# Single-round fp32 attention values and GpSimd layer-norm scaling in a fused cross-attention and expert-FFN kernel

**Profile.** The page is one execution under the profiler, slowest core; times in us unless marked ns, Lnnn a source line. Parts: engine busy times, 40 slices in busy tenths (PEclk is TensorE's granted clock), DMA queues, the critical chain, the costliest instruction groups (busy, mean ns, idle before and its releaser), DMA issues.

```text
span 251.9 us, 4477 instructions
## 1 busy us (share of the span) xinstructions
PE 204.2 (81%) x1500; PEld 134.6 (53%) x1500; DVE 181.5 (72%) x510; ACT 133.5 (53%) x266; POOL 86.0 (34%) x111
## 2 busy tenths in 40 slices
PE   0755866667998779995569699986999999999993
PEld 0644654546676467764557355543455545554551
DVE  4799999986699998889888945895454545444651
ACT  8888899755899786764117312820323232333221
POOL 2646679950798987776122100000000000000000
PEclk9997699977799975557557999997999999999999
DMA  7931051340050000000000000000010001000101
GB/s 215 351 121 42 4 83 27 60 85 5 5 84 6 3 5 0 4 0 3 0 0 3 0 3 0 0 0 0 0 46 0 0 0 42 0 3 0 33 9 42
DMA packets 24581, 8.07 MB, mean 32 GB/s; under 512 B 17712, under 2 KB 24016, under 8 KB 24560
## 3 DMA queue, kind: packets, MB, share of 16 engines
q1 hardware_dynamic: 24560, 7.80, 12.5%
HBM read 4.58 MB, written 1.05 MB: 22 GB/s over the span
## 4 chain that ended last, share of the span: by engine, by line
PE 45%; DVE 35%; issue 8%; POOL 6%; DMA 3%; SPq 1%; ACT 1%; POOLq 0%; DVEq 0%
PE ps L1167 13%; DVE mx L749 6%; PE ps L1105 5%; PE ps L1107 5%; PE ps L1106 5%; DVE yt L767 4%; PE ps L1146 4%; DVE x2n L785 3%; POOL rs L426 3%; PE ps L1029 3%; DMA cs<-in_ctx 2%; DVE U L891 1%; DVE G L900 1%; DMA QM<-mneg 1%; DVE Vh L726 1%
## 5 line engine op out<-in xcount | busy, mean ns | idle before, releaser
L621 ACT ACTIVATE sil<-ps,pb 128x512 f32<-128x512 f32 x36 | 24.7, 687 | 68.0 <-PE ps L1107 65.4
L891 DVE SCALAR_TENSOR_TENSOR U<-ps,pb,sil 128x512 f32<-128x512 f32 x32 | 24.0, 750 | 37.8 <-ACT sil L621 37.8
L1167 PE MATMUL ps<-G,w2s 128*128 128x512 f32 x72 | 40.6, 651 | 0.0
L471 POOL TENSOR_TENSOR shared<-shared 128x1024 f16<-128x1024 f32 x16 | 34.0, 2130 | 14.3 <-ACT shared L586 14.2
L749 DVE TENSOR_REDUCE mx<-ps 128x8 f32<-128x512 f32 x32 | 20.9, 688 | 5.4 <-PE ps L1003 5.1
L1105 PE MATMUL ps<-x2h,w1h 128*128 128x512 f32 x36 | 24.5, 681 | 0.0
L900 DVE TENSOR_TENSOR G<-ps,U 128x512 f32<-128x512 f32 x32 | 22.1, 691 | 1.2
L578 ACT ACTIVATE shared<-ps 128x512 f32<-128x512 f32 x32 | 17.9, 594 | 6.4 <-PE ps L1029 5.8
L974 PE MATMUL ps<-pa,xcT 128*128 128x128 f32 x32 | 8.5, 355 | 10.8 <-DVE Vl L738 10.6
L586 ACT CAST shared<-shared 128x1024 f16<-128x1024 f32 x16 | 16.7, 1045 | 0.5
L1146 PE MATMUL ps<-cT,sel 32*128 32x512 f16 x32 | 12.5, 391 | 5.5 <-DVE G L900 5.5
(11 more groups left out here) (134 smaller groups left out, 510.5 us busy)
## 6 DMA issues: line engine op xcount, KB each, us to landing
QM<-stq SPq DMA_DIRECT2D x16, 128.0 KB, 2.7
shared<-in_w SPq DMA_DIRECT2D x2, 576.0 KB, 6.3
xs<-in_x SPq DMA_DIRECT2D x4, 256.0 KB, 6.3
cs<-in_ctx SPq DMA_DIRECT2D x4, 256.0 KB, 5.1
out<-ob SPq DMA_DIRECT2D x4, 256.0 KB, 2.3
w2s<-in_w SPq DMA_DIRECT2D x1, 576.0 KB, 7.9
pa<-in_a SPq DMA_DIRECT2D x1, 512.0 KB, 5.2
QM<-mneg SPq DMA_DIRECT2D x16, 4.0 KB, 1.8
```

What stands on the lines that cost most here:

```text
L471: g_.tensor_tensor(Pl[:, i % 2], P32[:, i % 2], Ph[:, i % RP], ALU.subtract).then_inc(pl_ready, 1)
L621: a_.activation(sil[:, u % 2], bank(pair_of(u)[0]), ACT.Silu, bias=pb[:, B_B1 + j:B_B1 + j + 1]) \
L891: v_.scalar_tensor_tensor(out=dst, in0=bank(pair_of(u)[0] + 1), scalar=pb[:, B_B3 + j:B_B3 + j + 1], in1=sil[:, u % 2], op0=ALU.add, op1=A ...
L1167: t_.matmul(bank(6 + n % 2), w2s[:, P * j:P * j + P], G32[:, u % 4], start=j == JE, stop=j == JE - 1).then_inc(Y_part, 1)
```

**Timings so far.**

| what | value |
|---|---|
| median of 3 runs | 254.95 us (253.53 to 256.28) |
| the profiled execution | 253.68 us, span 251.9 us |
| mean granted TensorE clock | 0.876 of full speed |
| busy: PE, PEld, DVE, ACT, POOL | 81%, 53%, 72%, 53%, 34% |
| DVE in 40 slices | 4799999986699998889888945895454545444651 |
| ACT in 40 slices | 8888899755899786764117312820323232333221 |
| POOL in 40 slices | 2646679950798987776122100000000000000000 |
| PEclk in 40 slices | 9997699977799975557557999997999999999999 |
| L785 DVE x2n (second norm) x16 | 15.8 us busy, 990 ns each |
| L471 POOL Pl x16 | 34.0 us busy, 2130 ns each |
| L586 ACT Ph x16 | 16.7 us busy, 1045 ns each |

**Reference program.**

```python
x = x + _L0_xattn_ref(_layernorm(x), ctx_1024, ctx_1024, Wq, Wk, Wv, Wo)
x = x + _L0_ffn_ref(_layernorm(x), gate_w, gate_b, We1, ..., bs3)

# in _L0_xattn_ref, after the projections and the rotation:
scores = jnp.einsum('bhqd,bhkd->bhqk', q, k) * scale
attn = jax.nn.softmax(scores, axis=-1)
y = jnp.einsum('bhqk,bhkd->bhqd', attn, v)

def _layernorm(x, axis=-1, eps=1e-05):
    m = jnp.mean(x, axis=axis, keepdims=True)
    v = jnp.var(x, axis=axis, keepdims=True)
    return (x - m) / jnp.sqrt(v + eps)
```

**Modification.** P32 (the exponentials) and V stay fp32, and one fp32 matmul per head pair takes the place of three fp16 ones. ScalarE's copy to Ph, GpSimd's Pl and VectorE's Vl go away; exponentials are kept in three buffers instead of two. `norm` and `norm2` move from VectorE to GpSimd, the second one step later, and the transpose of its result and the copies of it go one step later too. The zeroing of V is one fp32 instruction over 4608 columns in place of two of 2304 32-bit words.

```diff
-    "turn_stacks": 6, "turn_x2": 30, "turn_m": 16, "logits": 33,
+    "turn_stacks": 6, "turn_x2": 31, "turn_m": 16, "logits": 33,
...
-    "store_y": 48, "hi_probs": 23, "store_x1": 27, "store_yT": 26, "store_x2": 30, "store_stacks": 7,
+    "store_y": 48, "store_x1": 27, "store_yT": 26, "store_x2": 31, "store_stacks": 7,
...
-        Vh = sb("Vh", [P, T, NP, VB], F16)
-        Vl = sb("Vl", [P, T, NP, VB], F16)
+        V = sb("V", [P, T, NP, VB])
...
+        P32 = shared[:, 0:1024 * RP].rearrange("p (s m) -> p s m", s=RP)
...
# gpsimd
-            def lo_probs(i):
-                pool.wait_ge(ph_ready, i + 1)
-                if i >= 2:
-                    pool.wait_ge(pv_done, i - 1)
-                g_.tensor_tensor(Pl[:, i % 2], P32[:, i % 2], Ph[:, i % RP], ALU.subtract).then_inc(pl_ready, 1)
...
+            def norm(i):
+                pool.wait_ge(rstds, i // TG + 1)
+                if i >= 2:
+                    pool.wait_ge(T_done, i - 1)
+                g_.tensor_scalar(xh[:, i % 2], xs[:, i], mv[:, i, 0:1], rstd[:, i:i + 1],
+                                 ALU.subtract, ALU.mult).then_inc(xh_ready, 1)
+            def norm2(i):
+                pool.wait_ge(rstd2_ready, i + 1)
+                if i >= RB:
+                    pool.wait_ge(xT_done, i - RB + 1)
+                g_.tensor_scalar(x2n[:, i % RB], xs[:, i], mv[:, i, 0:1], rstd[:, i:i + 1],
+                                 ALU.subtract, ALU.mult).then_inc(x2n_ready, 1)
...
# scalar
-            a_.memzero(Vh[:].rearrange("p t n w -> p (t n w)").bitcast(F32)).then_inc(vh_zero, 1)
-            a_.memzero(Vl[:].rearrange("p t n w -> p (t n w)").bitcast(F32)).then_inc(vl_zero, 1)
+            a_.memzero(V[:].rearrange("p t n w -> p (t n w)")).then_inc(vh_zero, 1)
...
-            def hi_probs(i):
-                for hb in range(2):
-                    act.wait_ge(exp_ready[hb], i + 1)
                 if i >= RP:
                     act.wait_ge(pv_done, i - RP + 1)
-                a_.copy(Ph[:, i % RP], P32[:, i % 2]).then_inc(ph_ready, 1)
+                a_.activation(P32[:, i % RP, 512 * hb:512 * hb + 512], bank(hb), ACT.Exp).then_inc(exp_ready[hb], 1)
...
# vector: norm, norm2 and lo_values removed
-                    v_.tensor_tensor(lo[:, :, b, :, 0:D], src, hi[:, :, b, :, 0:D], ALU.subtract) \
-                      .then_inc(vl_ready, 1)
...
# tensor
-                    t_.matmul(o, Ph[:, i % RP, c], Vh[:, i, n], start=True, stop=False)
-                    t_.matmul(o, Ph[:, i % RP, c], Vl[:, i, n], start=False, stop=False)
-                    last = t_.matmul(o, Pl[:, i % 2, c], Vh[:, i, n], start=False, stop=True)
+                    last = t_.matmul(o, P32[:, i % RP, c], V[:, i, n], start=True, stop=True)
```

More of the change, by code:

```diff
@@ L62 @@
     "turn_tile": 1, "project": 2, "turn_y": 26, "turn_out": 49, "turn_c": 42, "project_out": 27,
-    "turn_stacks": 6, "turn_x2": 30, "turn_m": 16, "logits": 33,
+    "turn_stacks": 6, "turn_x2": 31, "turn_m": 16, "logits": 33,
     "silu": 43, "negate_m": 17, "store_turned": 1, "exp_logits": 35, "exps1": 23, "exps0": 23,
-    "store_y": 48, "hi_probs": 23, "store_x1": 27, "store_yT": 26, "store_x2": 30, "store_stacks": 7,
+    "store_y": 48, "store_x1": 27, "store_yT": 26, "store_x2": 31, "store_stacks": 7,
     "weights_hi": 10, "hi_parts": 4, "zero_qm": 0, "store_cT": 42,
-    "route2": 36, "norm": 0, "rotate": 3, "find_max": 16, "divide": 25, "route4": 37, "norm2": 29,
-    "hi_values": 3, "nstats": 2, "route3": 36, "gated": 43, "route1": 35, "lo_values": 3, "residual": 49,
+    "route2": 36, "norm": 0, "rotate": 3, "find_max": 16, "divide": 25, "route4": 37, "norm2": 30,
+    "hi_values": 3, "nstats": 2, "route3": 36, "gated": 43, "route1": 35, "residual": 49,
     "read_logits": 33, "route0": 34, "stats2": 27, "route5": 37,
-    "lo_probs": 26, "add_rotated": 3, "lo_parts": 5, "lo_x2": 33, "deviation2": 30, "dev": 2,
+    "add_rotated": 3, "lo_parts": 5, "lo_x2": 33, "deviation2": 30, "dev": 2,
     "weights_lo": 12,
@@ L112, in program @@
         x2f = sb("x2f", [P, RB, P])
-        shared = sb("shared", [P, max(3 * J * P + K_N, 3072 + 512 * RP)])
+        shared = sb("shared", [P, max(3 * J * P + K_N, 1024 * RP)])
         pk = shared[0:2 * E, 3 * J * P:3 * J * P + K_N]
         wraw = [shared[:, n * J * P:(n + 1) * J * P] for n in range(2)]
-        P32 = shared[:, 0:2048].rearrange("p (s m) -> p s m", s=2)
-        Ph = shared[:, 2048:2048 + 512 * RP].bitcast(F16).rearrange("p (s m) -> p s m", s=RP)
-        Pl = shared[:, 2048 + 512 * RP:3072 + 512 * RP].bitcast(F16).rearrange("p (s m) -> p s m", s=2)
+        P32 = shared[:, 0:1024 * RP].rearrange("p (s m) -> p s m", s=RP)
         stk = sb("stk", [P, G, NS, TG * P], F16)
@@ L178, in program @@
         vh_zero = sem("vh_zero")
-        vl_zero = sem("vl_zero")
         consts = sem("consts")
@@ L194, in program @@
         vh_ready = sem("vh_ready")
-        vl_ready = sem("vl_ready")
         stackT_done = sem("stackT_done")
@@ L206, in program @@
         exp_ready = [sem(f"exp_ready{n}") for n in range(2)]
-        ph_ready = sem("ph_ready")
-        pl_ready = sem("pl_ready")
         pv_done = sem("pv_done")
@@ L451, in _ @@
                     pool.wait_ge(vh_zero, 1 + b)
-                ones = Vh[S * b:S * b + S].rearrange("p t n (b h w) -> p (t n) b h w", b=BT, w=VW)
+                ones = V[S * b:S * b + S].rearrange("p t n (b h w) -> p (t n) b h w", b=BT, w=VW)
                 g_.memset(ones[:, :, b, :, D], 1.0).then_inc(vh_zero, 1)
@@ L484, in lo_x2 @@
                   .then_inc(x2l_ready, 1)
+            def norm(i):
[10 more added lines that the diff above has]
+                                 ALU.subtract, ALU.mult).then_inc(x2n_ready, 1)
             for s in range(STEPS):
-                for i in tile_at(s, "lo_probs"):
-                    lo_probs(i)
+                for i in tile_at(s, "norm"):
+                    norm(i)
                 for i in tile_at(s, "add_rotated"):
@@ L496, in _ @@
                     deviation2(i)
+                for i in tile_at(s, "norm2"):
+                    norm2(i)
                 for g in next_group_at(s, "dev"):
@@ L575, in exps @@
                     act.wait_ge(wl_ready, 4)
-                if i >= 2:
-                    act.wait_ge(pl_ready, i - 1)
-                a_.activation(P32[:, i % 2, 512 * hb:512 * hb + 512], bank(hb), ACT.Exp).then_inc(exp_ready[hb], 1)
-            def hi_probs(i):
-                for hb in range(2):
-                    act.wait_ge(exp_ready[hb], i + 1)
                 if i >= RP:
                     act.wait_ge(pv_done, i - RP + 1)
-                a_.copy(Ph[:, i % RP], P32[:, i % 2]).then_inc(ph_ready, 1)
+                a_.activation(P32[:, i % RP, 512 * hb:512 * hb + 512], bank(hb), ACT.Exp).then_inc(exp_ready[hb], 1)
             def store_yT(i):
@@ L656, in _ @@
                     store_y(n)
-                for i in tile_at(s, "hi_probs"):
-                    hi_probs(i)
                 for i in tile_at(s, "store_x1"):
@@ L694, in norm_stats @@
                 v_.tensor_scalar(v, v, EPS, None, ALU.add).then_inc(aggrs, TG)
[L696 to L702, removed]
             def rotate(i):
@@ L724, in hi_values @@
                     src = bank(2 + i % 2)[rows, 2 * C:3 * C].rearrange("p (n h w) -> p n h w", h=2, w=D)
-                    dst = Vh[rows, i].rearrange("p n (b h w) -> p n b h w", b=BT, w=VW)
+                    dst = V[rows, i].rearrange("p n (b h w) -> p n b h w", b=BT, w=VW)
                     v_.tensor_copy(dst[:, :, b, :, 0:D], src).then_inc(vh_ready, 1)
[L728 to L737, removed]
-                    v_.tensor_tensor(lo[:, :, b, :, 0:D], src, hi[:, :, b, :, 0:D], ALU.subtract) \
-                      .then_inc(vl_ready, 1)
             def find_max(t):
@@ L778, in stats2 @@
                 v_.tensor_scalar(mv[:, i, 1:2], mv[:, i, 1:2], EPS, None, ALU.add).then_inc(ag2, 1)
[L780 to L786, removed]
             def read_logits(g):
@@ L916, in _ @@
                     route(r, 2)
-                for i in tile_at(s, "norm"):
-                    norm(i)
                 for i in tile_at(s, "rotate"):
@@ L926, in _ @@
                     route(r, 4)
-                for i in tile_at(s, "norm2"):
-                    norm2(i)
                 for i in tile_at(s, "hi_values"):
@@ L938, in _ @@
                     route(r, 1)
-                for i in tile_at(s, "lo_values"):
-                    lo_values(i)
                 for n in chunk_at(s, "residual"):
@@ L972, in project @@
                     pe.wait_ge(rot_done, 2 * (i - 1))
-                    pe.wait_ge(vl_ready, BT * (i - 1))
+                    pe.wait_ge(vh_ready, BT * (i - 1))
                 t_.matmul(bank(2 + i % 2)[:, 0:C], xcT[:, i % 2, 0:P], wq, start=True, stop=True)
@@ L1034, in values @@
             def values(i):
-                pe.wait_ge(pl_ready, i + 1)
+                for hb in range(2):
```

(3 more changed lines are left out.)

**Effect.** Run time went up by 5.2%.

The changed kernel takes 268.2 us (267.2 to 269.0) against 254.7 us before: a ratio of 1.052, with a 95% interval of 1.046 to 1.059. The profiled execution has a span of 266.2 us against 251.9 us, 14.3 us more.

A forecast was written before the change was run, and what follows sets the result against it. It took ScalarE as 80 to 90% busy in the projections, TensorE as the limit from about 94 to 115 us and VectorE in the routing; -4 + 1 + 11 + 3 - 3 = +8 us gave 263 us, range 247 to 276 us.

The forecast's parts named there:

- strongest objection: Value matmuls: a 36-column fp32 record takes about half the assumed time (0.11 us at the low clock); kernel at 249 us.
- The price of an fp32 matmul: Value tiles at the low clock: eight fp32 matmuls take 8 x 0.43 = 3.4 us, 2.6 us more than before.
- The six tiles at the low clock: Value tiles where TensorE is the limit: up to 2.6 us more each, less some vanishing waits, +11 us.
- The ten tiles before: Six to eight full-clock value tiles: about half the excess, mostly hidden by VectorE's 2.5 to 3.5 us a tile, +3 us.
- The routing: Routing, taken as bound by VectorE: the missing second norm gives back 3 us.
- The projections: Projections: VectorE's relief gives -4 us as ScalarE keeps its work; first norm queuing behind GpSimd's memsets costs +1 us.

**Why the prediction was right, and where its terms were off.**

The main cause of the slowdown is TensorE's fp32 matmuls of softmax numerators by values. An fp32 matmul with 128 weight columns and 36 moving ones leaves two records of about 0.11 us at the full clock and 0.22 us at the low one; the fp16 matmuls that it replaces follow one another every 0.025 us and 0.030 us at these two levels. Per tile of 128 tokens, the eight fp32 matmuls take 1.79 us (full clock) or 3.56 us (low clock), where 24 fp16 ones took about 0.6 and 0.84 us. In the changed kernel with fp16 numerators and values in the one round, which leaves out the low parts, the time was 244.9 us (one run) instead of 268.2 us. With fp32r in place of fp32, one record a matmul, it was 259.8 us.

The prediction was 263 us, 8 us more than before; the measured median is 13.5 us more. Its mechanism is the one that the runs show. Its range, 247 to 276 us, was wide enough to hold its strongest objection too, so that the time fell inside says little by itself. The span grew by 14.3 us, 6.3 us more than the sum, and the points below say where.

Point by point:

- **The price of an fp32 matmul.** The prediction took it from a 128-column fp32 matmul (0.43 us in two records) and argued, from a 16-column fp32r one that still took 0.21 us in its one record, that fewer columns would not shorten it; it foresaw 3.4 us a tile at the low clock. Measured: 3.56 us, and one with 128 columns still takes 0.43 us in the trace after. That was right, and the strongest objection, records of half that length and a kernel at 249 us, was wrong.
- **The six tiles at the low clock.** Foreseen +11 us, measured +12.2 us from the first value matmul of tile 11 to the last of tile 16. Right. TensorE was already the limit in most of it (19.97 us busy of 21.10 from 93.9 to 115 us), so most of the 6 x 2.72 = 16.3 us of longer value blocks went through to the end. About 4 us did not: before, TensorE still waited for VectorE in places there, the longest time 3.89 us, ahead of 121.3 us.
- **The ten tiles before.** Foreseen +3 us for six to eight tiles; there were ten, and they took +5.3 us, with 0.9 us more ahead of the first values. This is one term that was mis-sized: the prediction expected VectorE's 2.5 to 3.5 us a tile to hide most of the excess. But TensorE's own sum passed it: a tile at the full clock takes 3.7 us in the trace after (83.05 - 79.31 = 3.74 us from values to values), with the maxima, scores and projections beside the 1.79 us. In the last of the ten, from 90 to 102.7 us, a tile takes up to 4.8 us, and there the chain also waits for VectorE's division behind the values.
- **The routing.** Foreseen -3 us for the second norm gone from VectorE, measured -0.9 us behind the last values. The other mis-sized term: behind the last values GpSimd makes no Pl any more, and the four second norms that the chain before has there took 0.34 or 0.35 us each, 1.4 us together, and not the 0.99 us of the average. The part of the routing beside the last value tiles, where TensorE was the limit, could buy nothing.
- **The projections.** Foreseen -4 us for the Vl pieces and the first norm gone from VectorE and +1 us for that norm waiting behind GpSimd's memsets, -3 us in all; measured -3.3 us to the first scores. The sum is right by luck. With the norms put back on VectorE in the changed kernel the first scores start at 54.7 us, 6.1 us earlier than before the change, and with them on GpSimd at 57.5 us. So the fp32 values, with Vl given up, were worth 6.1 us there, and moving the first norm, counted as part of a gain, took 2.8 us back (in the kernel before, the same move brought the first scores from 60.8 to 60.4 us). VectorE fell from 18.61 us busy of 20 between 20 and 40 us to 10.13 us, while ScalarE stood at 20.00 of 20.00 with the norm on either engine, and GpSimd at 20.00 with it and at 16.35 without it.
- **The norms on GpSimd.** They are not the cause of the loss. Moved alone in the kernel before they gave 252.6 us (ratio 0.991). Moved back to VectorE in the changed kernel they gave 273.2 us (1.072), 5 us more than the changed kernel, but this is no gain from the work that VectorE gave up: between 60 and 80 us that kernel was granted 0.50 of the clock and the changed one 0.90, and its first three value tiles took 18.5 us instead of 10.7 us. These 7.8 us are more than the difference of the spans, 5.8 us. Outside them, the move of the norms costs the changed kernel 2.0 us.

The windows of the changed kernel show both limits, the projections and the low-clock stretch (busy us of PE, PEld, DVE, ACT, POOL; clock):

```profile
20.00:40.00 20.00, 12.94 (x94) 8.68 (x95) 10.13 (x38) 20.00 (x44) 20.00 (x32) 0.92 0.21 41
...
110.00:120.00 10.00, 9.87 (x50) 9.02 (x50) 2.13 (x10) 2.18 (x7) 2.07 (x4) 0.50 0.00 0
```

On the 0.11 us a record: the Trainium skill, page "TensorE: Matmul & The Clock Gate", section "LDWEIGHTS (loading the stationary operand)", puts a load of 128 columns at 128 / 1.2 = 107 ns, and its section on Fast Weight Load says that the fast path is off for fp32. At the full clock the trace agrees with both: 1.79 us / 16 = 112 ns a record, against 25 ns from one fp16 matmul to the next. The page gives the load time without the clock; here a record took twice as long, 222 ns, at 1.2 GHz, and the measurement decides. No run here takes the load apart from the rest of a record; what the traces show is that 36 moving columns cost as much as 128.

What stays open is why the clock fell where it did. The changed kernel was granted 0.50 from 60 to 64 us and 1.00 from there until about 101 us, with TensorE busy 15.90 us of the first 16. With the norms back on VectorE, or with fp32r values, TensorE was at 0.50 or 0.51 from 60 to 80 us, and in the first of these two it was busy without a break (20.00 us of 20). No run here separates what makes the difference.

**What to carry to other kernels.**

Fewer matmuls are not less TensorE time. With 128 weight columns, an fp32 matmul of 36 moving ones cost as much here as one of 128, so three fp16 rounds (24 records, 0.84 us at the low clock) beat one fp32 round (16 records, 3.56 us); count the records, and price them by their type and by the clock that the stretch is granted. Ask of each stretch which engine is the limit before work is moved: the relief of VectorE, ScalarE and GpSimd was worth some 7 to 10 us (an estimate: 10 us faster with one fp16 round, less up to 3 us for its fewer matmuls), and it showed only once TensorE's price was taken away. And when a variant comes out slower, compare the granted clock of each stretch before the difference is put down to the edit's work.

**What the runs showed of the hardware.**

- GpSimd's (x - mean)·rstd on 128x128 fp32 takes 0.80 us (means of 791 to 808 ns in the four kernels that run it there), VectorE's 0.35 us when nothing holds it up. The Trainium skill, page "GPSIMD Engine Reference", section "Engine selection", calls one-input work on GpSimd roughly line-rate; for this two-step form with per-partition scalars the trace shows a factor of 2.3.
- The 990 ns of the second norm on VectorE before the change were mostly waiting. Instances beside GpSimd's 2.13 us subtraction took up to 2.31 us, and 347 ns once that subtraction was gone. Of the 990 ns a tile that VectorE was rid of, 643 therefore go with Pl alone, without moving the norm.
- Between kernels that differ only in where two norms run, the clock granted from 60 to 80 us was 0.50 or 0.90. This made 7.8 us over three tiles, against 2.0 us the other way in all the rest of the kernel.
